# The rest operand moved to the third pass of split products, and tile 1's routing rows spread one expert at a time

**Profiler page.** How to read it: one execution, slowest core, us unless ns; L and a number is a source line. 1 busy time by engine, 2 the same in 40 slices (tenths; PEclk the granted TensorE clock), 3 DMA queues, 4 the chain that set the end, 5 groups by cost and what they waited for, 6 DMA issues and landing times.

```text
span 288.2 us, 6305 instructions; the slowest of 8 cores (284.5 to 288.2 us)
## 1 busy us (share of the span) xinstructions
PE 263.5 (91%) x1773; PEld 191.5 (66%) x1773; DVE 214.8 (75%) x555; ACT 202.8 (70%) x478; POOL 149.2 (52%) x123
## 2 busy tenths in 40 slices
PE   7898798999999978879999799999999899799995
PEld 4642474556788754657887586667877687577775
DVE  0627676797878888998879797888556883588785
ACT  2566949999765836877748678879857369576760
POOL 2134036696575544413356159365567339588850
PEclk9999999999999999999999999999999999999999
DMA  6899300000000000000000000022210003601001
GB/s 162 271 331 329 146 2 0 0 5 1 0 2 0 5 0 0 3 0 2 2 2 2 0 2 1 2 76 36 39 36 6 0 2 49 244 0 41 0 0 36
DMA packets 3552, 13.24 MB, mean 46 GB/s; under 512 B 416, under 2 KB 816, under 8 KB 3008
## 3 DMA queue, kind: packets, MB, share of 16 engines
q1 hardware_dynamic: 3520, 12.85, 14.9%
HBM read 12.29 MB, written 0.56 MB: 45 GB/s over the span
## 4 chain that ended last, share of the span: by engine, by line
PE 66%; DVE 14%; issue 7%; ACT 6%; DMA 5%; POOL 1%; DVEq 1%; SPq 0%; ACTq 0%; POOLq 0%
PE ps L563 9%; PE ps L714 8%; PE ps L564 7%; PE ps L565 7%; PE ps L617 4%; PE ps L813 4%; PE ps L827 3%; PE ps L815 3%; PE ps L814 3%; PE ps L764 3%; PE ps L664 3%; PE ps L753 2%; PE ps L646 2%; DMA kp<-r_rows 2%; DVE x_at L1168 2%
## 5 line engine op out<-in xcount | busy, mean ns | idle before, releaser
L1289 POOL TENSOR_TENSOR work<-work 128x512 f32<-128x512 f32 x32 | 40.8, 1277 | 38.8 <-ACT work L931 38.8
L945 ACT ACTIVATE work<-ps 128x512 f32<-128x512 f32 x64 | 38.4, 600 | 15.9 <-PE ps L565 14.5
L1168 DVE SCALAR_TENSOR_TENSOR x_at<-ps,r,x_at 128x128 f32<-128x128 f32 x128 | 35.9, 343 | 6.0 <-PE ps L714 5.1
L714 PEld LDWEIGHTS ps<-w,work 128*128 128x128 f32 x256 | 32.0, 191 | 6.7 <-issue 5.4
L714 PE MATMUL ps<-w,work 128*128 128x128 f32 x256 | 35.2, 280 | 0.6 <-POOL work L1289 0.4
L928 ACT ACTIVATE work<-work 128x512 f32<-128x512 f32 x32 | 20.3, 634 | 20.4 <-DVE work L1155 20.4
L490 POOL TENSOR_TENSOR s_lo<-work,s_hi 128x512 fp32r<-128x512 f32 x16 | 20.7, 1295 | 16.7 <-ACT s_hi L950 11.7
L950 ACT ACTIVATE s_hi<-work 128x512 fp32r<-128x512 f32 x33 | 21.1, 638 | 11.1 <-DVE work L1178 5.1
L1178 DVE SCALAR_TENSOR_TENSOR work<-work,ps 128x512 f32<-128x512 f32 x32 | 21.3, 682 | 7.9 <-ACT work L945 7.8
L1186 DVE SCALAR_TENSOR_TENSOR work<-work,ps 128x512 f32<-128x512 f32 x32 | 21.8, 683 | 6.7 <-ACT work L945 4.0
L1254 POOL TENSOR_TENSOR rs<-vv,minus_half 128x4 f32<-128x4 f32 (+1 forms) x8 | 9.7, 1216 | 31.3 <-DVE vv L1031 29.9
(11 more groups left out here) (203 smaller groups left out, 677.8 us busy)
## 6 DMA issues: line engine op xcount, KB each, us to landing
work<-w SPq DMA_DIRECT2D x1, 2048.0 KB, 17.7
w_sb<-w SPq DMA_DIRECT2D x1, 2048.0 KB, 24.9
kp<-r_rows SPq DMA_DIRECT2D x4, 512.0 KB, 8.2
Cw<-r_rows SPq DMA_DIRECT2D x5, 256.0 KB, 3.9
work<-w10T SPq DMA_DIRECT2D x1, 1024.0 KB, 11.1
w<-w20T SPq DMA_DIRECT2D x1, 1024.0 KB, 19.5
ex<-qk SPq DMA_DIRECT2D x1, 512.0 KB, 4.5
ctx_t<-ctxT SPq DMA_DIRECT2D x2, 256.0 KB, 8.7
```

The source lines that it names most:

```text
L714: mm = pe.matmul(BANK[b][:, P * s:P * s + P], s0[:, j % 3, P * s:P * s + P], w20[:, j, :], start=True, stop=True, skip_group_check=True)
L945: act.activation(s1t[:, j % 6, :] if t else th1[:, j % 2, :], BANK[b], ACT.Tanh, scale=0.5).then_inc(th1_ready[t], 1)
L1168: ins = dve.scalar_tensor_tensor(out=x_at[t][:, s, :], in0=BANK[yb][:, P * s:P * s + P], scalar=r0[t][:, s, j:j + 1], in1=x_at[t][:, s, :] ...
L1289: pool.tensor_tensor(s0[:, j % 3, :], s0[:, j % 3, :], g0[:, j % 3, :], ALU.mult).then_inc(s0_ready[t], 1)
```

**Starting point.**

| what | value |
|---|---|
| time, median of 3 runs (lowest to highest) | 289.16 us (288.92 to 289.26) |
| profiled execution: own time | 289.83 us |
| its span (slowest core, core 3) | 288.2 us |
| spans of cores 0 to 7 | 284.5, 287.3, 285.4, 288.2, 285.1, 286.9, 287.0, 285.8 us |
| granted TensorE clock, all cores | 1.00 |
| busy share: TensorE, VectorE, ScalarE, GpSimd | 91%, 75%, 70%, 52% |
| chain of waits: TensorE, VectorE, issue, ScalarE, DMA | 66%, 14%, 7%, 6%, 5% |

**Computes.**

```python
x = x + xattn0(layernorm(x), ctx)          # 8 heads of 64; keys = ctx @ Wk
x = x + ffn0(layernorm(x))                 # 16 experts of width 128, the best 4 of each token
x = x + xattn1(layernorm(x), ctx, ctx)     # 16 heads of 8
x = x + ffn1(layernorm(x))

def ffn1(x):                               # 8 experts of width 512, the best 2 of each token
    weights = softmax(x @ choice.T)
    k_w, k_idx = top_k(weights, 2)
    cw = sum(one_hot(k_idx, 8) * k_w[..., None], axis=-2)
    y = 0
    for e in range(8):
        y = y + cw[:, e:e + 1] * (silu(x @ W1[e]) @ W2[e])
    return y
```

**Modification.**

`mm3` now takes `lo*hi`, `hi*hi`, `hi*lo` in this order, and at the first chunk of a group it waits for `hi` before the first pass and for `lo` only before the third; this holds for `k0`, `h0` and `h1`. In a turned `y1` the passes keep their order, and the wait for `lo` moves from before the first to before the third pass. Tile 1's routing rows are spread by seven transfers of one row each, with a semaphore each, and its first two `acc1` steps stand two and one chunks later in the list.

```diff
-        c = j - LATE
-        if t and c >= 0 and c % C1 == C1 - 1 and turned(c, t):
-            steps += [("acc1", c // C1)]
+        for e in range(E1 - 1):
+            if t and j == C1 * e + C1 - 1 + LATE + max(0, 2 - e):
+                steps += [("acc1", e)]
...
-                        for i in range(E1 // 2):
-                            sp.dma_start(r_b[1][:, 2 * i:2 * i + 2, :].rearrange("p a n -> p (a n)"),
-                                         r_rows[1:2, 2 * TILE * i:2 * TILE * i + 2 * TILE].broadcast_to([P, 2 * TILE])
-                                         ).then_inc(r_spread[1][i], 16)
+                        for e in range(TURNED[1][1]):
+                            sp.dma_start(r_b[1][:, e, :], r_rows[1:2, TILE * e:TILE * e + TILE].broadcast_to([P, TILE])
+                                         ).then_inc(r_spread[1][e], 16)
...
-            def mm3(dst, l_hi, l_lo, r_hi, r_lo):
-                pe.matmul(dst, l_hi, r_lo, start=True, stop=False)
-                pe.matmul(dst, l_lo, r_hi, start=False, stop=False)
-                return pe.matmul(dst, l_hi, r_hi, start=False, stop=True)
+            def mm3(dst, l_hi, l_lo, r_hi, r_lo, rest=None):
+                pe.matmul(dst, l_lo, r_hi, start=True, stop=False)
+                pe.matmul(dst, l_hi, r_hi, start=False, stop=False)
+                if rest:
+                    pe.wait_ge(*rest)
+                return pe.matmul(dst, l_hi, r_lo, start=False, stop=True)
...
-                        pe.wait_ge(ctx_split_ready[t], 1)
+                        pe.wait_ge(ctx_hi_done[t], 1)
...
-                        pe.wait_ge(split_ready[t], 1)
+                        pe.wait_ge(in_hi_done[t], 1)
...
                     if j == 0:
-                        pe.wait_ge(split_ready[t], 2)
+                        pe.wait_ge(in_hi_done[t], 2)
...
+                        (split_ready[t], 2) if j == 0 else None).then_inc(full[b], 1)
                 elif name == "y1" and turned(j, t):
...
-                    wait_lo(pe, j, t)
+                    pe.wait_ge(hi_ready[t], nth(j, t) + 1)
...
                     pe.matmul(BANK[yb], w_lo, hi, start=(c == 0), stop=False)
                     pe.matmul(BANK[yb], w_hi, hi, start=False, stop=False)
+                    wait_lo(pe, j, t)
                     pe.matmul(BANK[yb], w_hi, lo, start=False,
...
-                        act.activation(in_hi[t][:, :], BANK[b], ACT.Copy,
-                                       **how)
+                        act.activation(in_hi[t][:, :], BANK[b], ACT.Copy, **how).then_inc(in_hi_done[t], 1)
...
-                        dve.wait_ge(r_spread[t][j // 2], 16)
+                        dve.wait_ge(r_spread[t][j], 16)
```

More of the change, by code:

```diff
@@ L408, in build_program @@
         r_sent = sems("r_sent")
-        r_spread = [[sem(f"r_spread_{t}_{i}") for i in range(2 if t == 0 else E1 // 2)] for t in range(TILES)]
+        r_spread = [[sem(f"r_spread_{t}_{i}") for i in range(2 if t == 0 else E1)] for t in range(TILES)]
         hi_ready = sems("hi_ready")
@@ L424, in build_program @@
         split_ready = sems("split_ready")
+        in_hi_done = sems("in_hi_done")
         bias_added = sems("bias_added")
@@ L607, in _ @@
                     wait_free(pe, b, name, j, t)
-                    mm3(BANK[b], A_hi[:, j, :], A_lo[:, j, :], op_hi[:, :], op_lo[:, :]).then_inc(full[b], 1)
+                    mm3(BANK[b], A_hi[:, j, :], A_lo[:, j, :], op_hi[:, :], op_lo[:, :],
+                        (ctx_split_ready[t], 1) if j == 0 else None).then_inc(full[b], 1)
                 elif name == "v0":
@@ L704, in _ @@
                             unread_products(b, UNREAD_H0)
-                        pe.wait_ge(split_ready[t], 1)
-                    mm3(BANK[b], w10_hi[:, j, :], w10_lo[:, j, :], in_hi[t][:, :],
-                        in_lo[t][:, :]).then_inc(full[b], 1)
+                        pe.wait_ge(in_hi_done[t], 1)
+                    mm3(BANK[b], w10_hi[:, j, :], w10_lo[:, j, :], in_hi[t][:, :], in_lo[t][:, :],
+                        (split_ready[t], 1) if j == 0 else None).then_inc(full[b], 1)
                 elif name == "y0":
@@ L800, in _ @@
                     wait_free(pe, b, name, j, t)
-                    mm3(BANK[b], w11_hi[:, j, :], w11_lo[:, j, :], in_hi[t][:, :],
-                        in_lo[t][:, :]).then_inc(full[b], 1)
+                    mm3(BANK[b], w11_hi[:, j, :], w11_lo[:, j, :], in_hi[t][:, :], in_lo[t][:, :],
+                        (split_ready[t], 2) if j == 0 else None).then_inc(full[b], 1)
                 elif name == "y1" and turned(j, t):
```

**After the run.** New time over old: 0.9895, so faster.

| what | before | after |
|---|---|---|
| time, median | 289.17 us (288.92 to 289.26) | 286.78 us (285.95 to 301.8) |
| ratio after to before | | 0.9895, 95% interval 0.9863 to 0.9928 |
| profiled execution: own time, span | 289.83, 288.2 us | 286.36, 284.7 us |
| spans of cores 0 to 7 | 284.5, 287.3, 285.4, 288.2, 285.1, 286.9, 287.0, 285.8 us | 283.7, 282.9, 283.9, 284.1, 282.5, 284.7, 283.2, 284.2 us |

A forecast was written before the change was run, and what follows sets the result against it. TensorE, 91% busy, was taken to bound the kernel where the change acts. The broadcast's 1.1 us plus 0.5 us for the waits made 1.6 us, hence 287.5 us, range 286.3 to 288.9 us.

The forecast's parts named there:

- The turned products: In the turned products, the wait for the rest operand rarely binds, so moving it gains 0 to 0.3 us.
- The broadcast: At tile 1's first routed sum: earlier rows and later asking end core 3's stall, gaining 0.9 to 1.4 us.
- Where the slowest core would end: At the end, cores 1, 5 and 6, less delayed, become the slowest at 286.9 to 287.3 us.
- The waits at group starts: At two group starts TensorE idles 1.3 and 0.8 us; about 0.5 us saved at each, half counted.
- The strongest way to a slower time: In 48 turned chunks, third-pass waits break the stream, up to 3.4 us, likely half: 290.9 us; chance of slower 0.06.

**Why the prediction had the direction and missed the size.**

The main cause: the gain of 3.0 us (ratio 0.9895) has two separate parts. The larger is the moved waits for rest operands, 1.8 us when made alone (ratio 0.9937, 0.9909 to 0.9965), and most of that is the turned products' wait: counted on cores that the broadcast did not hold up, 1.1 of 1.6 us. The smaller is the end of the stall on the broadcast of tile 1's routing rows, 0.9 us by moving the sums alone (ratio 0.9968, 0.9932 to 1.0004) or 1.1 us by splitting the transfers alone (ratio 0.9963, 0.9939 to 0.9986). The prediction said 1.1 us for the broadcast and 0.5 us for the waits, 1.6 us in all, that is 287.5 us in a range of 286.3 to 288.9 us; the ratio makes it 286.1 us.

- **The turned products, 0 to 0.3 us: the step that failed.** It was said that their wait for the rest operand rarely binds, and the sum put it at nothing. It was worth 1.0 us behind tile 1's last routing and 0.1 us before. Before the change, three turned products behind tile 1's routed sums started 0.2 to 0.4 us late, and the pass behind each another 0.08 us: 1.04 us in all on core 0, 1.24 us on core 3. With this one wait moved they vanish. With it put back in the changed kernel two came back (0.7 us, on two cores near full clock). The prediction had held that the passes follow each other there almost without a gap, and had read the list of waits, which shows 0.2 to 0.5 us; since a pass is drawn 0.40 us long and the next starts after 0.23 us, a stop of up to 0.17 us does not show as idle at all, and longer ones show shortened.
- **The broadcast, 0.9 to 1.4 us: right in size, in part by luck.** The reason given was half right. It said that a single row would land 4.5 to 5.5 us after its issue and that VectorE would also ask about 3 us later, and took both as needed. Either was enough by itself. VectorE did ask 2.7 us later with the sums moved alone (the prediction's 0.27 us a pass was read just behind a stop; elsewhere it is 0.23 us). In the changed kernel the first row landed 3.2 to 5.0 us after its issue on six cores, but 6.1 and 6.3 us on two, which is within what the first pairs took before (4.3 to 6.8 us), and there the later place of the sum did the work.
- **Where the slowest core would end: wrong.** The size rested on cores 1, 5 and 6 being delayed less and setting the end. Counted from the first layer norm, cores 1 and 6 had taken 1.4 to 1.5 us more than the cores without a stall, not the 0.5 and 0.7 us of idle time that the list of waits showed, and after the change seven of the eight cores took 273.8 to 274.0 us. The eighth, with 1.0 us of waiting for the broadcast left, took 274.5 us. What kept the gain by the moved sums or the split transfers alone near 1 us was in part something else: in the executions profiled, the last store of the output on the slowest core ended 0.9 to 1.2 us later than usual; why is open.
- **The waits at group starts, 0.5 us: right in sum by luck.** The prediction counted two group starts at which TensorE idled 1.3 and 0.8 us for a rest operand, took about 0.5 us as saved at each, and counted half. One came through in full and the other not at all. At tile 0's start of the second mixture the third pass started 0.84 us behind the start of the subtraction for the rest operand instead of 1.60 us, and 0.5 us of that stayed: the way to tile 0's routing became 6.2 us instead of 6.7 us. At tile 1's start of the first mixture (core 3) the first pass started 1.0 us earlier, 1.5 instead of 2.5 us after the start of the layer norm's statistics; but the next step on VectorE, the bias and clamp of `h0`, follows VectorE's own layer norm, and it came as late as ever: 4.4 us after that start in both kernels (102.81 to 107.22 before, 102.99 to 107.42 after). The distance from the first layer norm to the second mixture is 151.8 to 151.9 us in every kernel run here, on cores at full clock there.
- **The strongest way to a slower time: did not occur.** It was that the wait ahead of the third pass would break the stream of passes in many turned products, up to 3.4 us. No gap stands ahead of their third passes: in the changed kernel they start 0.23 us after the second ones, also where the rest operand was late.

**What to carry to other kernels.**

An accumulated product whose operands become ready at different times should take the late one in its last pass: here two passes of 0.23 us were enough to hide a delay of 0.24 to 0.36 us that had come back behind three of tile 1's seven routed sums. On TensorE, count the distances between starts of passes and not the idle time that a list of waits shows. A gain ahead of a step that another engine paces is given back there, as at the first mixture's start, so follow each gain to the next common point on every core before it goes into the sum.

**What the runs showed of the hardware that was not expected.**

Why the rest operand was late: GpSimd's subtraction takes 1.28 to 1.31 us, and VectorE's addition of two operands in SBUF 0.69 us. Where the two ran at once, one or both were stretched. On core 0 before, the subtractions at 248.34 and 254.27 us took 1.78 us beside additions of 0.69 us (the next subtraction started 1.74 and 1.75 us after them), and a stop ahead of a turned product follows each. The addition at 266.83 us took 1.82 us itself; VectorE's next silu started at 268.57 us only, the subtraction that needs it ended at 271.53 us, and the third stop ends at 271.88 us. The Trainium skill, page GPSIMD Engine Reference, section 1. Specifications, says that GpSimd shares its SBUF interfaces with VectorE and contends with VectorE instructions that have two SBUF inputs; these rows agree. That removing the overlap would remove the stops was not tried.

The broadcasts were issued 1.5 to 1.6 us after the write of the routing rows in most kernels (2.2 to 2.4 us on three cores in all), but 2.5 to 3.1 us after it on all cores of the changed kernel and 2.6 to 3.2 us on seven of eight with pairs of rows put back. These are the two kernels here that have both the moved sums and the turned products' moved wait; none of the runs tells why.
